# One merged query-key product in a dense attention layer, with the row term in a 257th value column

**Profile.** The page is one execution under the profiler, slowest core; times in us unless marked ns, Lnnn a source line. Parts: engine busy times, 40 slices in busy tenths (PEclk is TensorE's granted clock), DMA queues, the critical chain, the costliest instruction groups (busy, mean ns, idle before and its releaser), DMA issues.

```text
span 909.1 us, 12760 instructions
## 1 busy us (share of the span) xinstructions
PE 881.3 (97%) x4998; PEld 682.1 (75%) x4998; DVE 597.4 (66%) x910; ACT 520.5 (57%) x408; POOL 72.7 (8%) x105
## 2 busy tenths in 40 slices
PE   8999999999999999999989999999999999989995
PEld 5799999999995533323368875688888888878884
DVE  2887778666669767765994326486878688765233
ACT  4889999999996689996747511010111101134530
POOL 1011121111100040000020000000000000000000
PEclk9999999999999999999989999999999999999998
DMA  5477775333341378886000000000000000000001
GB/s 208 169 283 285 283 275 226 146 138 138 138 175 57 140 247 310 285 288 211 1 1 1 0 1 1 0 1 1 1 1 0 1 1 1 1 0 1 24 24 46
DMA packets 17798, 93.35 MB, mean 103 GB/s; under 512 B 1888, under 2 KB 7008, under 8 KB 7136
## 3 DMA queue, kind: packets, MB, share of 16 engines
q1 hardware_dynamic: 16784, 90.58, 26.6%
q10 hardware_dynamic: 976, 2.24, 0.7%
HBM read 57.16 MB, written 35.65 MB: 102 GB/s over the span
## 4 chain that ended last, share of the span: by engine, by line
issue 48%; PE 35%; ACT 10%; DVE 5%; POOL 1%; DMA 0%; DVEq 0%; POOLq 0%; ACTq 0%
PE ps L1041 25%; PE ps L1075 3%; ACT big L408 2%; ACT x_now L414 2%; ACT x_now L408 2%; ACT big L414 2%; PE ps L994 2%; DVE big L672 1%; DVE bn_st L639 1%; PE ps L959 1%; PE ps L1003 1%; PE ps L938 1%; PE ps L1020 1%; DVE big L677 1%; DMA wbd_x<-in_wbd 0%
## 5 line engine op out<-in xcount | busy, mean ns | idle before, releaser
L1041 PEld LDWEIGHTS ps<-mov_s,big 128*128 128x128 f32 x2048 | 231.0, 192 | 5.6 <-DVE big L582 3.1
L1041 PE MATMUL ps<-mov_s,big 128*128 128x96 f32 x2048 | 234.0, 276 | 0.2
L582 DVE TENSOR_TENSOR big<-big,adj_t 128x1024 f32<-128x1024 f32 x128 | 149.5, 1227 | 58.9 <-ACT big L387 58.1
L531 ACT ACTIVATE f_all<-f_all 128x1024 f32<-128x1024 f32 x32 | 33.8, 1057 | 218.2 <-DVE f_all L878 216.5
L382 ACT ACTIVATE big<-f_all,f_half 128x2048 f32<-128x2048 f32 x64 | 124.8, 1992 | 7.2 <-PE ps L1041 6.6
L387 ACT ACTIVATE big<-big 128x2048 f32<-128x2048 f32 x64 | 118.4, 1898 | 0.0
L1263 PE MATMUL ps<-node_a,f_all 128*128 128x257 f32 x512 | 115.5, 383 | 2.5 <-ACT f_all L531 2.5
L1236 PE MATMUL ps<-big,node_b 128*128 128x256 f32 x512 | 111.8, 379 | 0.0
L1263 PEld LDWEIGHTS ps<-node_a,f_all 128*128 128x128 f32 x512 | 97.5, 192 | 17.1 <-issue 2.7
L1236 PEld LDWEIGHTS ps<-big,node_b 128*128 128x128 f32 x512 | 96.7, 190 | 12.9
L1161 PE MATMUL ps<-wide,big_r 128*128 128x512 f32 x384 | 103.2, 403 | 2.8 <-ACT wide L494 2.0
(11 more groups left out here) (140 smaller groups left out, 959.0 us busy)
## 6 DMA issues: line engine op xcount, KB each, us to landing
odd_heads<-big SPq DMA_DIRECT2D x32, 1024.0 KB, 3.9
node_a<-in_adjT SPq DMA_DIRECT2D x16, 1024.0 KB, 6.0
f_all<-odd_heads SPq DMA_DIRECT2D x16, 1024.0 KB, 4.8
big<-odd_heads SPq DMA_DIRECT2D x16, 1024.0 KB, 4.8
x_now<-in_xT SPq DMA_DIRECT2D x2, 1024.0 KB, 7.1
x_now<-in_x SPq DMA_DIRECT2D x1, 2048.0 KB, 8.4
out<-x_now SPq DMA_DIRECT2D x4, 512.0 KB, 2.9
w_all<-in_weights ACTq DMA_DIRECT2D x1, 1792.0 KB, 7.9
```

What stands on the lines that cost most here:

```text
L582: v.tensor_tensor(tile[:, :, o:o + N // 2], tile[:, :, o:o + N // 2], row[:, :, o:o + N // 2], ALU.mult).then_inc(mask_done, 1)
L1041: mm = pe.matmul(ps[:, HEAD_BANKS * (k % 2) + b // PER_BANK, o:o + MOVING], att_tile(k)[:, :, b * P:(b + 1) * P], mov_s[:, k, :], start=Fa ...
```

**Old kernel.**

| | before |
|---|---|
| time, median of 3 | 910.33 us (909.91 to 911.04) |
| profiled execution | 910.91 us, its span 909.1 us |
| TensorE (PE) busy | 881.3 us (97%) |
| TensorE weight loads (PEld) busy | 682.1 us (75%) |
| VectorE (DVE) busy | 597.4 us (66%) |
| ScalarE (ACT) busy | 520.5 us (57%) |
| GpSimd (POOL) busy | 72.7 us (8%) |
| mean granted TensorE clock | 0.991 |
| x2, query and key products | 546.7 to 578.9 us of the span |
| first values, first scores, other values | 578.9 to 609 us |
| the eight attention steps' rest | 609 to about 822 us |

**Reference program.**

```python
def _L2_gnn_ref(x, adj_matrix, spatial_matrix, Wq, bq, Wk, bk, Wv, bv):
    query = x @ Wq + bq                  # x 2048x256, weights 256x256
    key = x @ Wk + bk
    value = x @ Wv + bv
    scale = 1.0 / jnp.sqrt(jnp.asarray(query.shape[-1], dtype=query.dtype))   # 1/16
    a = query @ key.T * scale
    a = a + adj_matrix + spatial_matrix  # both are adj
    attn = jax.nn.softmax(a, axis=-1)
    return attn @ value
...
x = _layernorm(x + _L0_gnn_ref(...), axis=-1)      # four heads of masked attention, two batch-normed MLPs
x = _layernorm(x + _L1_gnn_ref(x, adj, W), axis=-1) # relu(normalised adj @ x @ W)
x = _layernorm(x + _L2_gnn_ref(x, adj, adj, ...), axis=-1)
x = _layernorm(x + _L3_gnn_ref(x, adj, W, b), axis=-1)
```

**Modification.** Queries times keys is x (Wq Wk^T) x^T, plus a term of the query alone, a term of the key alone and a constant. The changed kernel gets both weights transposed and makes Wq Wk^T on chip in layer 0, in banks 3 and 4, in place of the four warming products, together with five single columns: Wk bq, Wq bk and bq.bk. ScalarE copies them out. One projection of the features by the merged weights, with Wk bq as bias, gives `feat_2`; the scores take `feat_1` itself as the other operand, and `feat_3` is gone. The term x (Wq bk), one number for each query, becomes the 257th column of the value products (`wv_x`, made by ScalarE); it is added to the row maximum and subtracted again. Value products come in 16 single blocks, 4 before the last projection chunk, 4 after it, 8 after the first scores. The high part of layer 3's split input moves to `node_b`, and its `ax_chunk` to `big`.

```diff
--- before.py
+++ after.py
@@ -98,6 +98,8 @@
         col_max = sb("col_max", [P, 2, ICH])
         row_max = sb("row_max", [P, 2])
         row_inv = sb("row_inv", [P, NB])
+        qk_add = sb("qk_add", [P, 5])
+        row_add = sb("row_add", [P, NB])
 
         feat_1 = big[:, 0:2 * N].rearrange("p (c n) -> p c n", c=FB)
         feat_2 = big[:, 2 * N:4 * N].rearrange("p (c n) -> p c n", c=FB)
@@ -106,10 +108,9 @@
         early = x_now[:, :, :].rearrange("p b f -> p (b f)").rearrange("p (k n) -> p k n", k=2)
         yT = node_a[:, 0:NB * F].rearrange("p (c n) -> p c n", c=FB)
         yh = node_b[:, :].rearrange("p (b f) -> p b f", b=NB)
-        feat_3 = node_b[:, :].rearrange("p (c n) -> p c n", c=FB)
         e_tmp = node_b[:, 0:2 * CH].rearrange("p (k n) -> p k n", k=2)
         r_tmp = node_b[:, 2 * CH:4 * CH].rearrange("p (k n) -> p k n", k=2)
-        ax_chunk = node_b[:, 0:FB * CH].rearrange("p (c n) -> p c n", c=FB)
+        ax_chunk = [t[:, 0:FB * CH].rearrange("p (c n) -> p c n", c=FB) for t in (node_b, big)]
         nodes = node_a[:, 0:NB * F].rearrange("p (b f) -> p b f", b=NB)
         vals = node_a[:, :].rearrange("p (b f) -> p b f", b=NB)
         adj_row = node_a[:, 0:NB * F].rearrange("p (k n) -> p k n", k=2)
@@ -118,7 +119,8 @@
         w_flat = w_all[:, :, :, :].rearrange("p w c f -> p (w c f)")
 
         big_r = [nc.alloc_sbuf_tensor_at(f"big_r{k}", [P, NB, F], F32R, offset=base["big"] + 4 * k * NB * F) for k in range(2)]
-        high = [big_r[1][:, :, :], big_r[0][:, :, :]]
+        node_r = nc.alloc_sbuf_tensor_at("node_r", [P, NB, F], F32R, offset=base["node_b"])
+        high = [big_r[1][:, :, :], node_r[:, :, :]]
         low_0 = big_r[0][:, :, :]
         low_1 = nc.alloc_sbuf_tensor_at("w_r", [P, (NG - 1) * GB, F], F32R, offset=base["w_all"])[:, :, :]
         low_2 = [nc.alloc_sbuf_tensor_at(n + "_r", [P, 2, F], F32R, offset=base[n])[:, :, :] for n in ("v0_s", "wv0_s")]
@@ -132,6 +134,7 @@
                 return low_2[b // 2][:, b % 2, :]
             return low_1[:, b, :]
 
+        wv_x = [t[:, :, :].rearrange("p a b -> p (a b)")[:, 0:F + 1] for t in (v0_s, wv0_s)]
         wide = nc.alloc_sbuf_tensor_at("wide", [P, NB, CH], F32R, offset=base["f1_all"])
 
         deg_rows = [t[:, :, :].rearrange("p a b -> p (a b)") for t in (v0_s, wv0_s)] \
...
...
@@ -472,6 +478,10 @@
             even_tanh(3)
             keep_degrees(2, 5)
             even_exp(2)
+            act.wait_ge(full["m"], 1)
+            for c in range(FB):
+                act.activation(w_all[:, W_Q, c, :], ps[:, 3 + c, 0:F], ACT.Copy).then_inc(kept["m"], 1)
+            act.activation(qk_add[:], ps[:, 4, F:F + 5], ACT.Copy).then_inc(kept["m"], 1)
             late_emb()
             even_exp(3)
             keep_rinv(1)
@@ -515,11 +525,15 @@
                         act.wait_ge(full["ax"], FB * (NC * layer + m) + c + 1)
                         if c == 0 and m:
                             act.wait_ge(full["z"], 2 * (NC * layer + m))
-                        act.activation(ax_chunk[:, c, :], ps[:, ax_bank(m) + c, :], ACT.Copy).then_inc(kept["ax"], 1)
+                        act.activation(ax_chunk[layer][:, c, :], ps[:, ax_bank(m) + c, :], ACT.Copy).then_inc(kept["ax"], 1)
                     if m + 1 < NC:
                         widen(layer, WIDE * (m + 2) - 1)
 
             drain_ax(0)
+            act.wait_ge(kept["deg"], NC)
+            for c in range(FB):
+                act.activation(wv_x[c][:, 0:F], w_all[:, W_V, c, :], ACT.Copy).then_inc(wv_ready, 1)
+                act.activation(wv_x[c][:, F:F + 1], qk_add[:, 2 + c:3 + c], ACT.Copy).then_inc(wv_ready, 1)
             drain("x2T", [(feat_1[:, c, i * CH:(i + 1) * CH], ps[:, chunk_bank(i) + c, :])
                           for i in range(NC) for c in range(FB)])
 
@@ -831,21 +845,16 @@
             self_loops(ALU.subtract)
 
 
-            for k in range(16):
-                i, c = divmod(k % 8, FB)
-                dst = (feat_2 if k < 8 else feat_3)[:, c, i * CH:(i + 1) * CH]
-                bank = chunk_bank(i) + c
-                v.wait_ge(full["qk"], k + 1)
-                if k < 8:
-                    ins = v.tensor_scalar(dst, ps[:, bank, :], par[:, BIAS_Q, c:c + 1], 1.0 / 16, ALU.add, ALU.mult)
-                else:
-                    ins = v.tensor_scalar(dst, ps[:, bank, :], par[:, BIAS_K, c:c + 1], None, ALU.add)
-                ins.then_inc(kept["qk"], 1)
-
-            def keep_values(k):
-                v.wait_ge(full["v"], k + 1)
-                v.tensor_tensor(vals[:, 2 * k:2 * k + 2, 0:F], ps[:, 4 + k % 4, :].rearrange("p (b f) -> p b f", b=2),
-                                row_s[:, 0:1, :].broadcast_to([P, 2, F]), ALU.add).then_inc(kept["v"], 1)
+            for k in range(8):
+                i, c = divmod(k, FB)
+                v.wait_ge(full["q"], k + 1)
+                v.tensor_scalar(feat_2[:, c, i * CH:(i + 1) * CH], ps[:, chunk_bank(i) + c, :], qk_add[:, c:c + 1], 1.0 / 16,
+                                ALU.add, ALU.mult).then_inc(kept["q"], 1)
+
+            def keep_values(b):
+                v.wait_ge(full["v"], b + 1)
+                v.tensor_scalar(row_add[:, b:b + 1], ps[:, 4 + b % 4, F:F + 1], qk_add[:, 4:5], 1.0 / 16, ALU.add, ALU.mult)
+                v.tensor_tensor(vals[:, b, 0:F], ps[:, 4 + b % 4, 0:F], row_s[:, 0, :], ALU.add).then_inc(kept["v"], 1)
 
             def keep_scores(n):
 
@@ -866,9 +875,14 @@
 
             def keep_row_max(n):
 
+                add = row_add[:, 2 * n:2 * n + 2]
                 v.wait_ge(t_full, n + 1)
                 v.tensor_reduce(row_max[:], ps[:, 6, 0:ICH].rearrange("p (b j) -> p b j", b=2), AX.X, ALU.max)\
-                    .then_inc(row_max_ready, 1)
+                    .then_inc(row_max_found, 1)
+                v.wait_ge(row_max_found, n + 1)
+                v.tensor_tensor(row_max[:], row_max[:], add, ALU.add).then_inc(row_max_whole, 1)
+                v.wait_ge(row_max_whole, n + 1)
+                v.tensor_tensor(row_max[:], row_max[:], add, ALU.subtract).then_inc(row_max_ready, 1)
 
             def shift(n):
 
@@ -897,13 +911,13 @@
                 ln_apply(2, g, 0)
                 split(1, 2, g)
 
-            for k in range(4):
-                keep_values(k)
+            for b in range(8):
+                keep_values(b)
             v.memset(vals[:, :, F:F + 1], 1.0).then_inc(kept["v"], 1)
             v.wait_ge(loops_set, 4)
             keep_scores(0)
-            for k in range(4, 8):
-                keep_values(k)
+            for b in range(8, NB):
+                keep_values(b)
             keep_row_max(0)
             shift(0)
             for n in range(1, NI):
@@ -1101,11 +1115,25 @@
                 pe.wait_ge(kept["enc"], k + 1)
                 if k in (1, 5):
                     pe.wait_ge(kept["deg"], 2 + k // 5)
+                elif k == 3:
+                    pe.wait_ge(kept["m"], 3)
 
             pe.wait_ge(kept["enc"], 6)
             degree_products(1, 1, range(NB))
             degree_products(2, 5, range(NB))
-            keep_warm(0, 4)
+            for c in range(FB):
+                for f in range(FB):
+                    pe.matmul(ps[:, 3 + c, 0:F], w_all[:, W_Q, f, c * P:(c + 1) * P], w_all[:, W_K, f, :],
+                              start=f == 0, stop=f == FB - 1)
+            for c in range(FB):
+                for col, w, bias in ((c, W_K, BIAS_Q), (2 + c, W_Q, BIAS_K)):
+                    for f in range(FB):
+                        pe.matmul(ps[:, 4, F + col:F + col + 1], w_all[:, w, f, c * P:(c + 1) * P], par[:, bias, f:f + 1],
+                                  start=f == 0, stop=f == FB - 1)
+            for f in range(FB):
+                mm = pe.matmul(ps[:, 4, F + 4:F + 5], par[:, BIAS_Q, f:f + 1].broadcast_to([P, P]), par[:, BIAS_K, f:f + 1],
+                               start=f == 0, stop=f == FB - 1)
+            mm.then_inc(full["m"], 1)
             to_nodes("emb", feat_2, first=emb_ready)
             for k in range(NC, 2 * NC):
                 rinv_to_rows(1, k, emb_late, k - NC + 1)
@@ -1171,7 +1199,7 @@
                         pe.wait_ge(kept["z"], 2 * m + (8 * layer + k + 1))
                         for b in (2 * k, 2 * k + 1):
                             for f in range(FB):
-                                mm = pe.matmul(ps[:, 2 + k, (b % 2) * F:(b % 2) * F + F], ax_chunk[:, f, b * P:(b + 1) * P],
+                                mm = pe.matmul(ps[:, 2 + k, (b % 2) * F:(b % 2) * F + F], ax_chunk[layer][:, f, b * P:(b + 1) * P],
                                                w_all[:, w, f, :], start=f == 0, stop=f == FB - 1)
                         mm.then_inc(full["z"], 1)
 
@@ -1196,34 +1224,33 @@
                                           x_now[:, i * BPC + t, c * P:(c + 1) * P], ident[:])
                     mm.then_inc(full["x2T"], 1)
 
-            def qk_chunk(w, i, first):
+            def q_chunk(i, first):
+                first()
```

(49 more changed lines are left out.)

**Forecast.** TensorE was taken to bound the kernel from the first graph layer's end to the first scores; 14.4 - 1.7 - 2.4 - 0.45 - 1.9 = 7.9 us less gave 902.4 us, range 900.3 to 905.5.

**After the run.** Faster: a run takes 0.64% less time than it did.

The changed kernel takes 904.64 us (903.90 to 905.30), the kernel before 910.38 us on the same chip: a ratio of 0.9936, 95% interval 0.9922 to 0.9949, or 5.7 us less. The profiled execution took 904.26 us, its span is 902.4 us.

A forecast was written before the change was run, and what follows sets the result against it.

The forecast's parts named there:

- The key projection is 13.7 us of TensorE time: Between first graph layer and first scores: removing 32 records of 512 columns, 0.43 us each, saves 13.7 us.
- a 0.74 us wait for the copy of the transposed features is filled: Before the first scores: value blocks fill TensorE's 0.74 us wait for the last copy, making 14.4 us less with the projection.
- 1.7 us of wait for the first kept value block: Value block 4 waits until VectorE, taking eight query tiles first, has kept block 0: about 1.7 us of idle TensorE.
- The transposed maxima start 2.4 us later behind the first scores: After first scores: only four value blocks instead of eight can run before the column maximum, costing some 2.4 us.
- 0.45 us for two more small operations on the row maximum, once: Two more small VectorE operations add 0.45 us once; in later steps they lie under 7 us of value products.
- The merge costs 4.0 us of TensorE and 1.9 us of path: Ahead of layer 0's node-major transposes: merged weights take 4.0 us, 2.1 us hidden by warming products and a wait, 1.9 remain.
- a single-column product costs a weight load: In the merge: 20 one-column records priced at 0.11 us each, as in the transposes; the range allows twice that.
- In layer 0 the merge costs the path 1.9 us, and, unsaid, nothing more: Layer 0: of the merge's 4.0 us, 1.9 us remain on the path; the sum has no further layer 0 cost.
- the clock is 1.00 from the end of layer 0 to the first scores: From the first graph layer's end to the first score products: TensorE bounds the kernel at a clock of 1.00.
- The strongest way to the other side: Merge holds back ScalarE, 32 steps turn on its late tiles, value hand-overs cost twice: about 913 us; chance of slower 0.03.

**Why the prediction was right, and which of its steps failed.**

The number held: 902.4 us was forecast with a range of 900.3 to 905.5 us, and 904.64 us measured; faster, as said. The gain was to be 7.9 us and is 5.7 us. The main cause of the gain is the key projection, 32 TensorE records of 0.43 us on the path that sets the end: with these products put back, their results unused, and nothing else changed, the kernel took 918.79 us, 14.1 us more. That the time lies inside the range is in part luck: the range was made for hand-overs and one-column products, and the costs came out 1.0 us lower than forecast, which left room for a loss that the sum did not have.

Step by step:

- *The key projection is 13.7 us of TensorE time, and a 0.74 us wait for the copy of the transposed features is filled.* Right. Put back, the records took 13.90 us of timeline, and no wait for that copy shows in the changed kernel.
- *1.7 us of wait for the first kept value block.* Right in kind: VectorE takes all eight query tiles first. It measured 1.30 us.
- *The transposed maxima start 2.4 us later behind the first scores, as four value blocks are ready to run instead of eight.* Right in kind: 23.8 us between the two instead of 21.7, so 2.1 us, of which 1.93 us is one wait of TensorE for VectorE.
- *0.45 us for two more small operations on the row maximum, once.* Measured 0.39 us; in later steps they lie under value products, and the traces from the first spread maxima to the end of the span differ by less than 0.1 us.
- *The merge costs 4.0 us of TensorE and 1.9 us of path; a single-column product costs a weight load.* Right: 8 records of 256 columns and 20 of one column start the transposes 1.7 us later, and 20 single columns took 2.2 us.
- These terms, as measured, are 13.7 + 0.7 - 1.3 - 2.1 - 0.4 - 1.7 = 8.9 us. The forecast of 7.9 us priced every cost a little high.
- *In layer 0 the merge costs the path 1.9 us, and, unsaid, nothing more.* This is the step that failed. The prediction said that the clock is 1.00 from the end of layer 0 to the first scores, and there it was, before and after; but the sum had no term for the clock anywhere else. In the profiled execution TensorE fell to its lower level in the transposes right behind the merge (5.36 us instead of 3.71) and in the decoder product of layer 0 (15.67 us instead of 13.97), both of which had run at its upper level; 1.1 us came back at the start of the next layer, where the stretch at the lower level was shorter than before. That is 2.3 us net, and 8.9 - 2.3 is the 6.7 us by which the span shrank, within 0.1 us.

By the medians 5.7 us are left of the 8.9, so 3.2 us are missing. The mean granted clock was 0.989 for the changed kernel in all four executions and 0.991 or 0.994 for the kernel before in eleven; 0.002 to 0.005 of 905 us would be 1.8 to 4.5 us. That is an estimate and a rough one: the mean also counts stretches in which TensorE has nothing to do, and the executions of the kernel before at 0.994 are only 0.4 us shorter than those at 0.991. So the 2.3 us are shown in the traced execution, and the clock as the cause of the whole 3.2 us is argued.

What lowers the clock is only partly settled. Behind the new 1.93 us wait for the thirteenth value block it fell in four of the five traces that have the wait unfilled, and in none of the three that lack the wait or fill it; with products of zeros in the two new pauses of the value products, and VectorE's hand-overs as late as before, the kernel took 902.63 us, 2.0 us less than the changed one. But the intervals overlap a little, and the changed kernel's trace had the full clock at that place anyway. Nor is it a matter of this wait alone: a wait of 2.49 us ahead of the last attention step, which all kernels have, was followed by the lower clock in six traces of eight; a wait of 1.30 us ahead of the fifth value block was not followed by it in any of five. In the transposes behind the merge it fell in four of six traces with the merge and in neither of the two without it. There TensorE has no pause, but 20 products of a single column each. That these products are what lets the clock fall was not tried apart from the rest of the merge. In front of the decoder product there is a pause of 2.1 us before and after, and the clock fell in three of seven traces; whether the change made that likelier is not shown. Filling this pause gave 903.37 us with an interval that overlaps the changed kernel's, which settles nothing.

The Trainium skill, TensorE: Matmul & The Clock Gate, section "HAM oscillation — how this bites in real kernels" and the one behind it, tells of kernels in which pauses between groups of matmuls make the clock swing between two levels. The traces here agree: 0.50 inside such a stretch and 1.00 outside, and one value pause followed by it in some executions and not in another. The same page says under "What you observe" that the moment at which the clock rises differs from run to run; here what differs is whether it falls: the same wait was followed by full clock in the changed kernel's trace (1.93 us) and by half clock in that of the kernel whose merged products lie in two later banks (1.92 us).

A first reading of the trace was that the transposes behind the merge were long because they wait for ScalarE's copies of the merged weights out of their bank. It was wrong. With the merge in two later banks the transposes took 3.69 us but the kernel 905.08 us, and in a kernel that kept the first banks and the wait they took 3.69 us as well.

The strongest way to the other side, that the merge holds back ScalarE and the 32 combine steps turn on its late tiles, did not come: from their first to their last product these steps took 117.4 us in both kernels.

The row term as a 257th column, kept apart, is the dear part of the change. It forces single blocks into the banks, and it is added to a maximum and taken off again. Without it, with value products in pairs of 256 columns, the kernel took 896.18 us (0.9843 of before, 0.9826 to 0.9859): 4.1 us less than the changed kernel by rows from the x2 transposes to the first spread maxima, and 8.5 us by the median. The traced execution, its slowest, shows 1.6 us more in the last attention step, at the full clock; the rest is not shown by rows.

**What to carry to other kernels.**

Where TensorE sets the time, products taken off it are gained one for one, but the sum needs a term for every pause and every run of tiny products that the change brings to TensorE: besides its own length, each can be followed by a stretch at half clock, 1.7 us here, as it was in most of the traces. Compare the granted clock stage by stage before explaining a group of instructions that grew. When a side column breaks the packing of a bank (257 columns where two blocks of 256 fitted), price the hand-overs of the smaller pieces, and ask whether the result needs that column at all.

**What the runs showed of the hardware that was not expected.**

- A wait of 1.92 to 1.94 us in an otherwise full TensorE was followed by a fall of its clock from 2.4 to 1.2 GHz in four traces of five; pairs of value products then started 0.86 us apart instead of 0.43. Waits of 2.12 and 2.49 us, which the kernel before has too, were followed by it in three of seven and six of eight, and a wait of 1.30 us in none of five.
- TensorE that is busy all the time, but with 20 products of one column (2.2 us), was followed by the lower clock in four traces of six. The same transposes behind other products and a wait of 1.08 us ran at full clock in both traces that have them.
- The loss came in equal pieces: in each of 17 stretches over eight traces, 1.7 us of clock were missing. Executions of one kernel differed by 4.5 us (915.13 to 919.64) and 5.1 us (899.70 to 904.80), where the kernel before stayed within 1.5 us over eleven executions (909.66 to 911.16).
